# First four row gathers of a mixture-of-experts stage: offsets read from the full index table

## The chip, the cores and the metric

The kernel runs on one core of a Trainium2 chip. The metric is the device time of one execution in microseconds (us). A core has a matrix engine (TensorE, "PE" in the profile, with its weight loads as "PEld"), VectorE ("DVE"), ScalarE ("ACT"), GpSimd ("POOL") and SyncE ("SP"); each runs its own list of instructions in order, and they wait for each other by semaphores. A "q" behind an engine's name (POOLq) is its sequencer: register, branch and semaphore instructions, which aren't counted as busy time.

## The reference

Two residual blocks stand behind each other on `x` of 4 x 256 tokens x 256 features: a gated attention block and a gated mixture of experts. Only the second one touches the change:

```
def _moe(x, gate_w, gate_up_proj, down_proj, shared_gate_w, shared_up_w, shared_down_w):
    scores = jax.nn.softmax(xf @ gate_w.T, axis=-1)
    topk_w, topk_idx = jax.lax.top_k(scores, K)          # K = 6 of E = 64 experts
    ...
    buf_tok = jnp.full((E, CAP), T, jnp.int32).at[sorted_e, pos].set(sorted_tok, mode='drop')
    buf_w = jnp.zeros((E, CAP), x.dtype).at[sorted_e, pos].set(sorted_w, mode='drop')
    xp = jnp.concatenate([xf, jnp.zeros((1, h), x.dtype)], axis=0)
    gx = xp[buf_tok]                                     # CAP = 64 rows for each expert
    gu = jnp.einsum('ech,ehi->eci', gx, gate_up_proj)
    g, u = jnp.split(gu, 2, axis=-1)
    hid = jax.nn.silu(g) * u
    eo = jnp.einsum('eci,eih->ech', hid, down_proj) * buf_w[..., None]
    routed = jnp.zeros((T + 1, h), x.dtype).at[buf_tok.reshape(-1)].add(eo.reshape(-1, h))[:T]
    shared = jax.nn.silu(xf @ shared_gate_w.T) * (xf @ shared_up_w.T) @ shared_down_w.T
    return (routed + shared).reshape(b, s, h)
```

## The kernel before

Each engine has its instruction list written out by hand; there is no scheduler. The attention block takes about the first 630 us. Then comes the expert stage:

- The normed tokens and their expert scores are stored as rows of 322 numbers in a table in memory, `rows_dram` (the store is counted on the semaphore `rows_stored`).
- TensorE computes the shared expert, while VectorE finds the first 64 tokens of each expert by rounds of "take the eight largest, then strike them out". The result, `tok`, is turned by TensorE (L1703) into `work_ps`, of 128 slots x 32 pairs of experts.
- VectorE copies this twice: into `idx_all` (L1302, cast to integers, 128 x 32) and into `tok_slot` (L1303). Either copy adds one to the semaphore `idx_ready`.
- From then on the experts are worked off in 32 pairs, two experts with 64 slots each filling the 128 partitions. GpSimd gathers the pair's 128 rows from `rows_dram` into one of four buffers of `gx` (RING = 4) with an indirect DMA, whose 128 offsets come from a column of a tile in on-chip memory. TensorE transposes the rows (L1711), multiplies them by the up weights (L1721), transposes the hidden values (L1737), multiplies by the down weights (L1743) and adds the result to `out_ps` by a one-hot matrix (L1729); ACT and VectorE do what lies between. The program of each engine does pairs 0 to 3 written out, then a hardware loop over groups of four, then the last four.

The gathers are issued by `gathers(it, first)` on GpSimd: once for group 0, then in a hardware loop for groups 1 to 7. In every call GpSimd first copies the four columns of the group out of `idx_all` into the small tile `idx_cur` (L629, semaphore `idx_copied`), as the loop's column number is a register. Then it issues four indirect DMAs (L638), with column u of `idx_cur` as offsets. In the loop it waits ahead of each gather until the buffer of `gx` is free again (`gxT_filled`, `w_slot_ready`). Each of these waits is followed by `pool.sem_inc(pool_turn, 1)`, which makes of the wait an instruction of the sequencer of its own; `pool_turn` itself is waited for by nobody. Ahead of group 0 GpSimd waits for `idx_ready` and `rows_stored`.

On TensorE, `pairs` transposes the rows of pair i+1 ahead of the up matmuls of pair i, so that the first up matmul comes behind the landing of gathers 0 and 1 (semaphores `gx_loaded[0]`, `gx_loaded[1]`). The expert weights of pairs 0 to 3 are loaded by SP long before; later ones are loaded when `down_done` tells that a buffer is free.

Of the kernel before, what the change touches and what calls it, by code (L numbers as in the profile page):

```python
# [5 lines left out]
def flamingo_kernel(nc: bass.Bass, t: dict, out: bass.AP):  # L6
# [26 lines left out]
    RING = 4  # L33
# [11 lines left out]
    with ctx:  # L45
# [3 lines left out]
        def sem(name):  # L49
            return ctx.enter_context(nc.semaphore(name))  # L50
# [87 lines left out]
        def sm(name, shape, dt=F32):  # L138
            return sb(name, shape, dt, of=ctx)
# [30 lines left out]
        idx_all = sm("idx_all", [P, NPAIR], mybir.dt.uint32)  # L170
        idx_cur = sm("idx_cur", [P, RING], mybir.dt.uint32)
# [28 lines left out]
        pool_turn = sem("pool_turn")  # L200
# [66 lines left out]
        idx_copied = sem("idx_copied")  # L267
# [223 lines left out]
        def _(pool):  # L491
# [132 lines left out]
            def gathers(it, first):  # L624
                if not first:
                    for u in range(RING):
                        pool.wait_ge(gx_loaded[u], it * 16)
                        pool.sem_inc(pool_turn, 1)
                nc.gpsimd.tensor_copy(idx_cur[:, :], idx_all[:, bass.ds(it * RING, RING)]).then_inc(idx_copied, 1)  # L629
                pool.wait_ge(idx_copied, it + 1)  # L630
                pool.sem_inc(pool_turn, 1)
                for u in range(RING):
                    if not first:
                        pool.wait_ge(gxT_filled, it * RING + (u - RING + 1))
                        pool.sem_inc(pool_turn, 1)
                        pool.wait_ge(w_slot_ready, it * RING + (u - RING + 1))
                        pool.sem_inc(pool_turn, 1)
                    nc.gpsimd.indirect_dma_start(gx[:, u, :], None, rows_dram[:, :],  # L638
                                                 bass.IndirectOffsetOnAxis(idx_cur[:, u:u + 1], 0)
                                                 ).then_inc(gx_loaded[u], 16)  # L640

            gathers(0, True)
            with pool.Fori(1, NIT) as it:
                gathers(it, False)
# [1150 lines left out]
```

## Time and profile before

| | us |
|---|---|
| median of three runs | 809.79 (809.17 to 809.99) |
| profiled execution, its own time | 810.1 |
| span of the profile, from first to last instruction | 808.3 |
| PE busy in the span | 724.2 (90%) |
| DVE busy | 607.9 (75%) |
| ACT busy | 466.1 (58%) |
| POOL busy | 458.4 (57%) |
| mean granted TensorE clock | 0.967 of full speed |

The span leaves out 1.8 us of the profiled execution's own time. Busy shares are means over stages with different limits; the change concerns a few us near 665 us of the span, so what counts is which wait ends last there.

### The profile page before, as it was taken

How to read it: one execution, taken by the hardware profiler on the slowest of the kernel's cores; microseconds unless marked ns; L12 is line 12 of the kernel's file. 1: busy time of each engine (PE TensorE's matmuls, PEld its weight loads, DVE VectorE, ACT ScalarE, POOL GpSimd, SP SyncE). 2: the span in 40 equal slices, each digit the busy share in tenths (PEclk: the TensorE clock that was granted, in tenths of full speed). 3: DMA queues.
4: the chain of work that ended last, by engine and by line, in shares of the span. 5: the costliest groups of instructions: out<-in, count | busy, mean ns of one | idle time of the engine just before them, and what ended most of it. 6: DMA issues, size and time to landing. Idle time of an engine off the chain costs nothing.

```text
span 808.3 us, 15347 instructions
## 1 busy us (share of the span) xinstructions
PE 724.2 (90%) x4857; PEld 588.7 (73%) x4857; DVE 607.9 (75%) x1312; ACT 466.1 (58%) x1178; POOL 458.4 (57%) x592
## 2 busy tenths in 40 slices
PE   3548999899999989999998999998978788999996
PEld 2547778687888878888887788887766555777775
DVE  6866888788888878889886978988887673445544
ACT  3655767667686776768676776866654222222221
POOL 3464777666777766677775667676766223222220
PEclk9778999999999999999999999999999796999999
DMA  5320000101000010000001010000001104666661
GB/s 184 96 67 1 27 28 1 40 30 38 1 27 28 1 54 27 27 2 27 28 1 53 2 34 1 27 1 2 1 13 48 64 3 119 196 194 189 196 187 53
DMA packets 44478, 42.74 MB, mean 53 GB/s; under 512 B 3717, under 2 KB 43386, under 8 KB 44410
## 3 DMA queue, kind: packets, MB, share of 16 engines
q1 hardware_dynamic: 42874, 36.62, 14.9%
q0 software_dynamic: 1536, 5.28, 2.4%
q8 instruction: 35, 0.57, 0.3%
q14 instruction: 33, 0.27, 0.1%
HBM read 39.52 MB, written 2.37 MB: 52 GB/s over the span
## 4 chain that ended last, share of the span: by engine, by line
PE 61%; DVE 20%; issue 6%; ACT 6%; POOL 4%; SPq 2%; DMA 1%; POOLq 0%; DVEq 0%; ACTq 0%
PE out_ps L1729 9%; PE proj_ps L1465 6%; PE s_ps L1509 6%; PE pT_ps L1518 5%; PE proj_ps L1450 5%; DVE q_tok L1088 5%; PE aux_ps L1479 4%; PE aux_ps L1528 4%; PE aux_ps L1542 4%; PE proj_ps L1441 4%; PE work_ps L1721 3%; POOL rstd L529 3%; DVE pT_sb L1113 3%; DVE ss L1068 2%; PE work_ps L1743 2%
## 5 line engine op out<-in xcount | busy, mean ns | idle before, releaser
L544 POOL TENSOR_SCALAR p_sb<-p_sb,psum_row 128x256 f32<-128x256 f32 x256 | 125.1, 504 | 66.9 <-DVE psum_row L1107 65.7
L798 ACT ACTIVATE p_sb<-s_ps,negmax 128x256 f32<-128x256 f32 x256 | 118.2, 472 | 64.9 <-DVE negmax L1102 63.8
L1528 PE MATMUL aux_ps<-pT_sb,v_sb 128*128 128x512 f32 x256 | 120.7, 593 | 3.7 <-DVE pT_sb L1113 3.7
L1113 DVE COPY pT_sb<-pT_ps 128x512 f32<-128x512 f32 x128 | 87.7, 686 | 44.2 <-PE pT_ps L1518 43.8
L1509 PE MATMUL s_ps<-kT,qT 128*128 128x256 f32 x768 | 112.2, 289 | 8.3 <-DVE qT L1098 6.1
L551 POOL TENSOR_TENSOR y_bf<-y_bf,mg_bf 128x512 bf16<-128x512 bf16 x64 | 85.8, 1341 | 58.8 <-DVE mg_bf L1125 58.8
L1509 PEld LDWEIGHTS s_ps<-kT,qT 128*128 128x128 f32 x768 | 97.6, 190 | 18.4 <-issue 18.4
L1102 DVE TENSOR_REDUCE negmax<-s_ps 128x2 f32<-128x512 f32 x128 | 86.5, 683 | 5.9 <-PE s_ps L1509 5.6
L529 POOL TENSOR_TENSOR rstd<-var,minus_half 128x8 f32<-128x8 f32 (+1 forms) x64 | 86.6, 1353 | 5.5 <-POOL var L525 0.4
L554 POOL TENSOR_TENSOR catq<-y_bf,mg_bf 128x512 fp32r<-128x512 bf16 x64 | 79.5, 1242 | 5.0
L1729 PE MATMUL out_ps<-eo,onehot 128*128 128x256 f32 x512 | 74.4, 298 | 0.6 <-ACT eo L908 0.6
L1542 PE MATMUL aux_ps<-wpT,catq 128*128 128x256 f32 x512 | 69.1, 288 | 5.9 <-DVE wkvT L1019 4.8
L1518 PE MATMUL pT_ps<-ident,p_sb 128*128 128x128 f32 x512 | 72.9, 276 | 0.9 <-POOL p_sb L544 0.7
L1465 PE MATMUL proj_ps<-wqT,xq 128*128 128x256 f32 x512 | 69.6, 291 | 4.5 <-DVE k_tok L1077 4.5
L1729 PEld LDWEIGHTS out_ps<-eo,onehot 128*128 128x128 f32 x512 | 66.4, 194 | 9.9 <-issue 8.6
L638 POOL DMA_INDIRECT gx<-rows_dram,idx_cur x32 | 33.0, 1031 | 69.4 <-DVE w_slot L1312 60.0
L1465 PEld LDWEIGHTS proj_ps<-wqT,xq 128*128 128x128 f32 x512 | 66.2, 198 | 4.9 <-DVE wqT L1030 4.7
L1528 PEld LDWEIGHTS aux_ps<-pT_sb,v_sb 128*128 128x128 f32 x256 | 44.0, 190 | 35.1 <-issue 35.1
L1542 PEld LDWEIGHTS aux_ps<-wpT,catq 128*128 128x128 f32 x512 | 63.2, 190 | 6.8 <-DVE wkvT L1019 5.5
L1068 DVE TENSOR_REDUCE ss<-sq 128x8 f32<-128x1024 f32 (+1 forms) x64 | 60.5, 945 | 7.7 <-ACT sq L733 3.9
L1518 PEld LDWEIGHTS pT_ps<-ident,p_sb 128*128 128x128 f32 x512 | 60.5, 142 | 6.6 <-POOL p_sb L544 2.5
L908 ACT ACTIVATE eo<-work_ps,w_slot 128x256 fp32r<-128x256 f32 x32 | 15.1, 473 | 82.9 <-PE work_ps L1743 82.9
(180 smaller groups left out, 1406.8 us busy)
## 6 DMA issues: line engine op xcount, KB each, us to landing
w_up_a<-in_L_ffn_gate_up_proj SPq DMA_DIRECT2D x16, 384.0 KB, 3.6
w_up_b<-in_L_ffn_gate_up_proj SPq DMA_DIRECT2D x16, 384.0 KB, 3.5
wp_raw<-in_L_xattn_wproj SPq DMA_DIRECT2D x16, 256.0 KB, 2.9
w_down_a<-in_L_ffn_down_proj SPq DMA_DIRECT2D x16, 192.0 KB, 3.6
w_down_b<-in_L_ffn_down_proj SPq DMA_DIRECT2D x16, 192.0 KB, 3.6
w_raw<-in_L_xattn_w_kv_x SPq DMA_DIRECT2D x8, 256.0 KB, 4.1
w_raw<-in_L_xattn_wq SPq DMA_DIRECT2D x7, 256.0 KB, 2.7
w_raw<-in_L_xattn_wqx SPq DMA_DIRECT2D x7, 256.0 KB, 3.0
```

The lines of the kernel that those rows point to most:

```text
L529: nc.gpsimd.tensor_tensor(rstd[:, at], var8[:, at], minus_half[:, 0:w], ALU.pow).then_inc(rstd_ready, 1)
L544: ins = nc.gpsimd.tensor_scalar(p_sb[:, r, st, :], p_sb[:, r, st, :], rsum[:, r, st:st + 1], 1.0, ALU.mult, ALU.mult)
L551: nc.gpsimd.tensor_tensor(yc_bf[:, ty, :], yc_bf[:, ty, :], mg_bf[:, ty, :], ALU.add).then_inc(catq_ready, 1)
L798: ins = nc.scalar.activation(p_sb[:, r, st, :], s_ps[:, r % 2, st, :], ACT.Exp, bias=negmax[:, r, st:st + 1], accum_out=psum_row[:, r, st: ...
L1102: nc.vector.tensor_reduce(negmax[:, r, :], s_ps[:, r % 2, :, :], AX.X, ALU.max, negate=True).then_inc(max_ready, 1)
L1113: nc.vector.tensor_copy(pT_sb[:, r // 2, r % 2, :, :], pT_ps[:, r % 2, :, :]).then_inc(pT_ready, 1)
L1465: ins = nc.tensor.matmul(proj_ps[:, t, x * 256:(x + 1) * 256], xq[:, s.b, 3 * x, c, t * P:(t + 1) * P], wqT[:, s.gi, part, c, x * 256:(x + ...
L1509: ins = nc.tensor.matmul(s_ps[:, k % 2, st, :], qT[:, a, ty, h, st * P:(st + 1) * P], kT[:, b, ty, s.gi, :], start=(i == 0), stop=(i == 2))
L1518: ins = nc.tensor.transpose(pT_ps[:, r % 2, tt, st * P:(st + 1) * P], p_sb[:, r, st, tt * P:(tt + 1) * P], ident[:, :])
L1528: ins = nc.tensor.matmul(aux_ps[:, f.bank, :], v_sb[:, (2 * s.n + tt) % VRING, ty, s.gi, :], pT_sb[:, ty, :, tt, :], start=(tt == 0), stop ...
L1542: ins = nc.tensor.matmul(aux_ps[:, f.bank, tt * H:(tt + 1) * H], catq[:, s.gi, blk, tt * P:(tt + 1) * P], wpT[:, s.gi, part, blk, :], star ...
L1729: ins = nc.tensor.matmul(out_ps[:, n, :], onehot[:, u % 2, n * P:(n + 1) * P], eo[:, part, :], start=False, stop=False, skip_group_check=True)
```

## The change

In group 0 the copy into `idx_cur` and the wait for it are dropped; the four gathers of group 0 take column u of `idx_all` itself (columns 0 to 3 of the table are those of group 0). In the loop all stays, but the value that `idx_copied` is waited for is one lower, since one copy less was made.

```diff
@@ -626,9 +626,10 @@
                     for u in range(RING):
                         pool.wait_ge(gx_loaded[u], it * 16)
                         pool.sem_inc(pool_turn, 1)
-                nc.gpsimd.tensor_copy(idx_cur[:, :], idx_all[:, bass.ds(it * RING, RING)]).then_inc(idx_copied, 1)
-                pool.wait_ge(idx_copied, it + 1)
-                pool.sem_inc(pool_turn, 1)
+                    nc.gpsimd.tensor_copy(idx_cur[:, :], idx_all[:, bass.ds(it * RING, RING)]).then_inc(idx_copied, 1)
+                    pool.wait_ge(idx_copied, it)
+                    pool.sem_inc(pool_turn, 1)
+                idx = idx_all if first else idx_cur
                 for u in range(RING):
                     if not first:
                         pool.wait_ge(gxT_filled, it * RING + (u - RING + 1))
@@ -636,7 +637,7 @@
                         pool.wait_ge(w_slot_ready, it * RING + (u - RING + 1))
                         pool.sem_inc(pool_turn, 1)
                     nc.gpsimd.indirect_dma_start(gx[:, u, :], None, rows_dram[:, :],
-                                                 bass.IndirectOffsetOnAxis(idx_cur[:, u:u + 1], 0)
+                                                 bass.IndirectOffsetOnAxis(idx[:, u:u + 1], 0)
                                                  ).then_inc(gx_loaded[u], 16)
```

The first place is GpSimd's list at group 0, behind the eight products of the shared expert (`s_act`), as a difference from the kernel before (-) to the changed one (+):

```order
 L614 TENSOR_TENSOR s_act<-s_up,sg_act 128x192 [waits shared_T_filled,shared_silu_ready] x6
-L629 COPY idx_cur<-idx_all 128x4 [waits rows_stored,idx_ready]
-L638 DMA gx<-rows_dram,idx_cur 128x322 [waits idx_copied]
-L638 DMA gx<-rows_dram,idx_cur 128x322 x3
-L643 UNCONDITIONAL_BRANCH
-L643 ISA
+L639 DMA gx<-rows_dram,idx_all 128x322 [waits rows_stored,idx_ready]
+L639 DMA gx<-rows_dram,idx_all 128x322 x3
+L644 UNCONDITIONAL_BRANCH
+L644 ISA
```

The copy is gone, and the first gather now has the waits that the copy had, with no sequencer instruction between the wait for `idx_ready` and the gather. The second place is the head of GpSimd's loop over groups 1 to 7, before:

```order
L629 ISA [waits gx_loaded0,gx_loaded1,gx_loaded2,gx_loaded3]
L629 COPY idx_cur<-idx_all 128x4
L630 REGISTER_ALU
L634 REGISTER_ALU [waits idx_copied]
L638 DMA gx<-rows_dram,idx_cur 128x322 [waits gxT_filled,w_slot_ready]
```

and in the changed kernel:

```order
L629 ISA [waits gx_loaded0,gx_loaded1,gx_loaded2,gx_loaded3]
L629 COPY idx_cur<-idx_all 128x4
L635 REGISTER_ALU [waits idx_copied]
L639 DMA gx<-rows_dram,idx_cur 128x322 [waits gxT_filled,w_slot_ready]
L635 REGISTER_ALU
```

One register addition (`it + 1`) has left the loop; the copy stays there, behind the same four waits.

## Rows read from the trace of the kernel before

**Rows 1.** The chain that ended last: start us, us, what it was.

```profile
663.87 0.20 DVE idx_all L1302
664.07 0.06 issue
...
664.36 0.88 issue
665.25 1.17 POOL gx L638
...
666.78 2.97 DMA gx<-rows_dram,idx_cur
...
669.85 0.66 PE work_ps L1711 x2
```

**Rows 2.** Timeline of PE: start, duration, line, operation, count, idle before and releaser.

```profile
663.52 0.30 PE L1703 MATMUL work_ps<-pick,tok 64*64 64x32 f32 x4
668.63 0.66 PE L1711 MATMUL work_ps<-ident,gx 128*128 128x128 f32 x2 [4.80 <-DMA gx<-rows_dram,idx_cur]
...
704.89 0.44 PE L1711 MATMUL work_ps<-ident,gx 128*128 128x128 f32 x2
```

**Rows 3.** Timeline of POOL: the copy, and some of its gathers.

```profile
664.13 0.18 POOL L629 COPY idx_cur<-idx_all 128x4 uint32<-128x4 uint32 x1 [3.79 <-DVE idx_all L1302]
665.25 1.23 POOL L638 DMA_INDIRECT gx<-rows_dram,idx_cur  x1 [0.93 <-POOL idx_cur L629]
666.78 0.95 POOL L638 DMA_INDIRECT gx<-rows_dram,idx_cur  x1 [0.30 <-issue]
...
683.20 1.50 POOL L638 DMA_INDIRECT gx<-rows_dram,idx_cur  x1 [5.61 <-DVE w_slot L1312]
...
692.15 1.22 POOL L638 DMA_INDIRECT gx<-rows_dram,idx_cur  x1 [1.05 <-issue]
...
699.07 0.94 POOL L638 DMA_INDIRECT gx<-rows_dram,idx_cur  x1 [3.02 <-DVE w_slot L1312]
...
782.37 0.95 POOL L638 DMA_INDIRECT gx<-rows_dram,idx_cur  x1 [3.02 <-DVE w_slot L1312]
```

**Rows 4.** Timeline of DVE at the same places.

```profile
663.98 0.18 DVE L1303 COPY tok_slot<-work_ps 128x32 f32<-128x32 f32 x1
...
683.84 0.74 DVE L1325 TENSOR_SCALAR onehot<-iota_t,tok_slot 128x1024 fp32r<-128x1024 f32 x1
...
697.98 0.30 DVE L1312 TENSOR_SCALAR w_slot<-gx 64x1 f32 x2
```

**Rows 5.** Views of lines 638, 637, 643: us and times; or ns min/median/max, first to last.

```profile
  DVE w_slot L1312: 60.0, 21
...
  PE work_ps L1711: 5.4, 2
...
L637 POOLq EVENT_SEMAPHORE  x28: 17/17/17, 673.0 to 781.6; - x28
...
L643 POOLq ALU_OP  x7: 32/32/32, 687.0 to 782.2; - x7
```

**Rows 6.** Stretches: window, us, PE busy (instructions), granted clock, DMA share, GB/s.

```profile
663.80:668.60 4.80, 0.03 (x2) 0.80 0.18 43
668.60:673.50 4.90, 3.27 (x15) 0.50 0.33 94
673.50:680.60 7.10, 7.10 (x33) 0.52 0.44 132
680.60:684.50 3.90, 3.90 (x33) 1.00 0.45 132
```

**Rows 7.** Two earlier waits of PE, each with a stretch behind it.

```profile
559.51 0.95 PE L1509 MATMUL s_ps<-kT,qT 128*128 128x256 f32 x6 [2.41 <-DVE qT L1098]
...
561.00:564.30 3.30, 3.30 (x18) 0.50 0.00 0
...
595.30 0.95 PE L1509 MATMUL s_ps<-kT,qT 128*128 128x256 f32 x6 [2.15 <-DVE qT L1098]
...
595.30:602.00 6.70, 6.70 (x54) 1.00 0.00 1
```

## The prediction

> **What bounds the kernel now.** I read the chain that ended last first, at the seam between the routing and the expert pairs. There it leaves TensorE: the index cast on VectorE ends at 664.07, GpSimd's copy starts 0.06 later and takes 0.18, and the first gather begins at 665.25, after 0.88 us in which the profile shows no wait [rows 1, 3]. The second gather follows, its data land 2.97 us after its start, and only then does TensorE go on with L1711. So the reader is to see a chain of small steps on which every other engine hangs. The timeline of TensorE says the same from the other side: it ends L1703 at 663.82, sits idle for 4.80 us and is released by the landing of a gather [rows 2]. Behind this seam TensorE is the bound again: a stretch of 3.90 us holds 3.90 us of its work [rows 6]. The view of line 638 shows that gathers hold TensorE up only at this place: two waits of L1711 for a gather, 5.4 us together [rows 5]. In the loop the gather of 692.15 fills the buffer that L1711 reads at 704.89 [rows 2, 3].
>
> **What the change removes.** One copy, the wait for it, and a sequencer instruction, all between 664.07 and 665.25, that is 1.18 us of the chain. What it puts there is the same gather behind the wait for the cast. The price hangs on one unknown: how long after 664.07 does a gather start that carries the wait itself? No row of before shows one. The code makes every wait ahead of a gather an instruction of its own, and the gather comes behind it. The bounds:
>
> - As late as the gathers in the loop. L1312 ends at 698.28 and the gather that it lets go starts at 699.07, which is 0.79 later [rows 3, 4]. The start is then 664.86, and the gain 1.18 - 0.79 = 0.39.
> - As soon as the copy, which had the same waits: 0.06 [rows 1, 3]. The gain is 1.12.
> - Between: gathers that stand in the queue behind each other begin 0.30 after the end of the one before [rows 3]. The gain is 1.18 - 0.30 = 0.88.
> - The 0.79 can be parted at the last gather of the loop. The wait instruction L637 is at 781.6, the sequencer is at L643, behind the gather, at 782.2, and the gather starts at 782.37 [rows 3, 5]. So some 0.6 are the sequencer's work on the gather and 0.2 the start on GpSimd.
>
> I take 0.2, and with it a gain of 1.18 - 0.2 = 0.98, rounded to 1.0. The reason: GpSimd has stood idle for 3.79 us when the cast lets the copy go [rows 3], so the 0.6 can be spent then, if an instruction's wait comes behind the sequencer's part. The copy with its 0.06 shows that for a copy it does.
>
> On that point a rule of the Trainium skill speaks (Perfetto Trace Analysis, section "DMA Instruction — SWDGE (GPSIMD)"): a GpSimd DMA is decoded and pushed into a wait queue first, waits for its semaphores there, and moves on to the cores when they are satisfied. By that rule the 0.6 lies ahead of the release and the sum is near 1.0; by the row with 0.79 alone it would be 0.39. No row here shows a gather of that form, so the trace neither agrees nor disagrees yet.
>
> **What else moves.** The gather's own duration I leave at 1.23 [rows 3], although most others take 0.94 or 0.95. VectorE rests from 664.16 on [rows 4], so its work isn't the reason as it may be at 683.20, where a gather of 1.50 has the 0.74 of the one-hot build inside it. The first gather of the program is simply slower here, and I see no reason in the change why it should not stay so. The offsets are the same four bytes in each partition, from a wider tile: nothing is added. The second gather starts 1.53 after the first, and what follows it is timed by the landings. `tok_slot` is there at 664.16 and the weights of the first pairs long before, so nothing else can become the last wait of pair 0. In the loop one register addition of a few hundredths of a us goes; it lies under the 12.7 us between gather and use (704.89 - 692.15), so it counts for nothing, and so would its return. The waits in the loop and those of SP follow `down_done`, `gx_loaded` and the like, so all of it moves ahead together, to the end.
>
> **TensorE's clock** can give something back. The granted clock drops from full (2.4 GHz) to half (1.2 GHz) during the 4.80 us of idleness, and comes back at the end of 673.50 to 680.60 [rows 6]. A pair's round takes 7.10 us there and 3.90 at full clock, so a round at half clock costs 3.2 us more. With the wait at 3.8 us instead of 4.80, will the clock still fall? It did after a wait of 2.41, where the matmuls from 561.0 to 564.3 ran at half clock, and did not after 2.15 [rows 7]. A wait of 3.8 is well above both, so I keep the drop as it is and move it with the work.
>
> **The sum.** 810.1 - 1.0 = 809.1 for the profiled execution. This execution was 0.31 above the median of the three runs, so on that scale it is 809.79 - 1.0 = 808.8. That is 0.12% less, inside the 0.2% (1.62 us) that a measurement of this kernel can about tell from no change; the three runs themselves spread over 0.82.
>
> **The rivals.**
>
> 1. The gather starts 0.79 after the release after all, because the sequencer works on a gather only once its wait is over. For it: every gather behind a wait of the loop does (21 were released by L1312 [rows 5]). Against it: there the wait is an instruction ahead. Gain 0.39: 809.4.
> 2. The start is early, but the clock rises at the same moment as now, while the work has moved 1.0 ahead. Then 1.0 us more of work is done at half clock, which at full clock would take 1.0 x 3.90 / 7.10 = 0.55; 0.45 is given back, and 0.55 stays: 809.2. What speaks against it is only that the drop may just as well move.
> 3. The first gather also loses its extra 0.28 (1.23 to 0.95), as the copy ahead of it is what makes it slow: 1.26 in all, 808.5. For it: the gather of 692.15, behind a copy too, takes 1.22. Against it: the gather of 683.20 is long without a copy.
> 4. The shorter wait or another order of work lets the clock rise half a round (3.5 us) earlier: another 1.6, with the 1.0 that is 807.2, faster by more than can be mistaken. For it: TensorE is 100% busy from 673.50 on. Against it: it stays at half clock for nearly all of these 7.10 us.
> 5. The other side: the clock rises one round later, at about 686 instead of 680, so that the pair behind runs at half clock too. The price is 3.2, less the 1.0 gained: 812.0, slower. It decides from where the 1.0 is used up: 1.0 / 0.45 = 2.2 us more at half clock. Against it: the work in front of the rise is the same, in the same order.
> 6. The copy wasn't the delay at all, and the first gather's 0.88 is a preparation that starts when the cast is done and takes as long as both: 809.8. Against it: in the queue a gather starts 0.30 behind the one before, so 0.88 isn't what every gather needs.
>
> **How the numbers follow.** Forecast 0.45; rival 1: 0.22; 2: 0.12; 3: 0.09; 4: 0.06; 5: 0.04; 6: 0.02. The cases with gains between 0.4 and 1.3 hold 0.88. With the spread of the runs around them, the range from 807.9 to 809.9 takes in the forecast and rivals 1, 2, 3 and 6 and leaves out 4 and 5 with their 0.10, and the tails. Faster by over 0.2% (below 808.17): rival 4 with 0.06, and 0.06 from the lower tails of the forecast and of rival 3, together 0.12. Slower: rival 5, 0.04. The rest, 0.84, is within 0.2%.
>
> **What would show it.** In the changed kernel's timeline, the cast still ends near 664.07, and the next instruction of POOL is a gather from `idx_all`. Its start tells the unknown: 664.2 to 664.4 for the forecast, 664.9 for rival 1. The idle time of TensorE ahead of L1711 should read about 3.8 instead of 4.80 (4.4 by rival 1, 3.5 by rival 3). The gather's duration, 1.23 or 0.95, parts rival 3. The stretch at half clock should begin and end near 666 and 679; an end at 680 speaks for rival 2, and at 675.5 or 686 for 4 and 5. The rounds from there on should take 3.9 to 4.0 as now. I'm wrong if the gather starts later than 665.25, or if the half clock's length changes by over 2 us.

## The result, and the profile after

Over 22 runs each, the changed kernel takes 807.83 us in the median (805.8 to 809.28) and the kernel before 809.16 (807.65 to 809.99). The ratio is 0.998 with a 95% interval of 0.9974 to 0.9986, that is 1.1 to 2.1 us less. The forecast was 808.8 with a range from 807.9 to 809.9. The direction was right, but the time lies 0.07 below the range, and the gain of 1.0 us lies just outside the interval. The profiled execution took 808.39 us, with a span of 806.6.

The step itself came close to the forecast. GpSimd's timeline of the changed kernel (start, duration, engine, line, operation, then the idle time before and its releaser; its lines are one higher than before behind the copy of L629):

```profile
663.59 1.22 POOL L639 DMA_INDIRECT gx<-rows_dram,idx_all  x1 [4.03 <-DVE tok_slot L1304]
665.12 0.95 POOL L639 DMA_INDIRECT gx<-rows_dram,idx_all  x1 [0.31 <-issue]
```

VectorE's timeline at the same place:

```profile
663.10 0.19 DVE L1303 CAST idx_all<-work_ps 128x32 uint32<-128x32 f32 x1 [0.74 <-PE work_ps L1704]
663.20 0.18 DVE L1304 COPY tok_slot<-work_ps 128x32 f32<-128x32 f32 x1
```

And TensorE's:

```profile
662.75 0.30 PE L1704 MATMUL work_ps<-pick,tok 64*64 64x32 f32 x4
667.00 0.66 PE L1712 MATMUL work_ps<-ident,gx 128*128 128x128 f32 x2 [3.95 <-DMA gx<-rows_dram,idx_all]
```

The cast ends at 663.29 and the gather starts 0.30 later, instead of 1.18 [rows 1]. It still takes 1.22, against 1.23 [rows 3]. TensorE's wait is 3.95 us, against 4.80 [rows 2]: 0.85 less. The view of GpSimd names the copy of `tok_slot` as the gather's releaser, but the kernel waits there for one count of `idx_ready`, which the cast gives. The chain shows why the start is early. Its columns are start, us, what:

```profile
663.34 0.03 POOLq L644
...
663.45 0.14 issue
663.59 3.27 DMA gx<-rows_dram,idx_all
```

L644 belongs to GpSimd's sequencer and stands behind all four gathers. It first runs 0.05 us after the cast, before the copy of `tok_slot` ends (663.38) and before the first gather has begun, so the sequencer was done with all four gathers by then. In the kernel before, the sequencer came to that line (L643 there) only behind the work of the first gather:

```profile
666.45 0.05 POOLq L643
```

Behind the seam the stretches are those of before, moved (window, us, PE busy, granted clock, DMA share, GB/s):

```profile
667.00:671.80 4.80, 3.25 (x13) 0.50 0.30 89
671.80:678.90 7.10, 7.05 (x33) 0.52 0.45 133
678.90:682.80 3.90, 3.90 (x33) 1.00 0.47 131
```

They answer to the last three of [rows 6], with the same clock and, to 0.1 us, the same lengths. From the first L1712 to the end of the span are 139.60 us, against 139.67 before. So in these two traces the seam gives 0.86 of the 1.7 us by which the spans differ (808.3 and 806.6). Most of the rest, 0.77, lies ahead of the change: L1704 starts at 662.75, where L1703 started at 663.52 [rows 2], though up to there both kernels do the same. What differs there is the granted clock. It is 0.88 before and 0.86 after in the first 100 us, and 0.84 before and 0.89 after in the 32 us up to 662 (columns as above; the first two lines are from before, the last two from after):

```profile
0.00:100.00 100.00, 61.80 (x352) 0.88 0.25 76
630.00:662.00 32.00, 28.14 (x116) 0.84 0.12 42
0.00:100.00 100.00, 62.08 (x358) 0.86 0.24 76
630.00:662.00 32.00, 26.77 (x115) 0.89 0.12 42
```

So the profile left one question: is the gain the seam's 0.86 and the rest chance, or does the clock give something of its own?

### The profile page after: what moved, and what is told of

Its sections match the earlier page's. It is cut to its first block, busy times and chain, and to the rows that moved or that the text cites. A ratio compares the mean times of both kernels' runs of the same rounds, so it can differ in the third digit from the quotient of the medians.

```text
span 806.6 us, 15338 instructions
## 1 busy us (share of the span) xinstructions
PE 722.1 (90%) x4857; PEld 587.1 (73%) x4857; DVE 607.9 (75%) x1312; ACT 466.6 (58%) x1178; POOL 457.7 (57%) x591
## 4 chain that ended last, share of the span: by engine, by line
PE 62%; DVE 19%; issue 6%; ACT 5%; POOL 4%; SPq 2%; DMA 1%; POOLq 0%; DVEq 0%; ACTq 0%
PE out_ps L1730 9%; PE proj_ps L1466 7%; PE s_ps L1510 6%; PE proj_ps L1451 6%; PE pT_ps L1519 5%; PE aux_ps L1543 5%; DVE q_tok L1089 5%; PE aux_ps L1529 5%; PE aux_ps L1480 4%; PE proj_ps L1442 4%; PE work_ps L1722 3%; POOL rstd L529 3%; PE work_ps L1744 2%; DVE ss L1069 2%; DVE pT_sb L1114 2%
## 5 line engine op out<-in xcount | busy, mean ns | idle before, releaser
L639 POOL DMA_INDIRECT gx<-rows_dram,idx_cur x28 | 28.2, 1006 | 68.1 <-DVE w_slot L1313 59.9
```

## The experiments

The traces of all twelve runs, with the two above, each read at the same points (us, from start to start where no end is named; "first gx" is the first transposition of gathered rows, L1711 before; the last column is good to 0.05, as the spans are given to 0.1):

| trace | cast's end to first gather | L1703 to first gx | first gx to the end |
|---|---|---|---|
| before | 1.18 | 5.11 | 139.67 |
| before, 2nd | 1.18 | 5.07 | 139.59 |
| before, 3rd | 1.18 | 5.15 | 139.30 |
| changed | 0.30 | 4.25 | 139.60 |
| changed, 2nd | 0.30 | 4.19 | 139.74 |
| changed, 3rd | 0.31 | 4.21 | 138.53 |
| changed, 4th | 0.30 | 4.24 | 139.61 |
| wait apart | 0.97 | 4.85 | 138.29 |
| gather ahead | 0.27 | 3.94 | 138.32 |
| before, filled long | 1.18 | 8.06 | 135.61 |
| changed, filled long | 0.30 | 6.35 | 135.59 |
| before, filled short | 1.18 | 5.12 | 135.46 |
| changed, filled short | 0.30 | 4.26 | 135.42 |
| changed, filled, gather ahead | 0.27 | 3.91 | 135.49 |

### Both kernels again

The kernels are those of before and after, without an edit. The second trace of before:

> The kernel before, unchanged, as a control, and to see the granted clock of its single runs, which the runs of before don't list. Every theory: no difference from before, within 0.1%, some 809.2 us. Theory A (the gather starts 0.9 us earlier, and on top the shorter wait of TensorE leaves less work at half clock in part of the executions) expects a mean granted clock below the 0.970 that the runs of the changed kernel show, about 0.968, and hardly a run at 0.975. Theory B (the gain is the 0.9 us alone, and what was measured above it is chance) expects the same spread of clocks as in the changed kernel.

Median 809.05 us over 11 runs, ratio to before 0.9997 (0.9988 to 1.0006). The third:

> The kernel before again, as the control of the two runs ahead of it and for a third trace. No difference from before. From the first L1711 to the end 138.3 or 139.6: if the short stretch shows here too, it isn't the change that makes it.

809.28 us over 11 runs, ratio 1.0006 (0.9994 to 1.0018). The changed kernel a second, third and fourth time:

> The changed kernel, unchanged, to see how well its gain repeats. Theory A: 1.3 to 1.7 us less than before in the mean again, with some runs near 805.8 us at a granted clock of 0.975. Theory B: 0.9 us less, and no such group of runs.

808.58 us over 11 runs, ratio 0.999 (0.9981 to 0.9999): a mean gain of 0.75 us, with no run near 805.8.

> The changed kernel once more, as its gain was 1.7 us in the mean in the first comparison and 0.7 us in the second. Theory B (0.86 us in the chain, the rest is where the clock's stretches happen to lie in the runs of a comparison): the mean over all comparisons moves towards 0.9, this one 0.3 to 1.5. Theory A (something over 0.86 is the kernel's own, by less work at half clock): this one again 1.3 to 1.7. In its trace: start of the gather 0.30 after the cast, L1703 to the first L1712 4.2 in either case.

808.13 us over 11 runs, ratio 0.9985 (0.9976 to 0.9994).

> The same kernel again, for a second trace and more runs; as the run ahead of it. The two traces tell how far the place of the clock's rise moves for one and the same kernel: the time from the first L1712 to the end is 138.3 where the half-clock stretch is short (as in the traces of own_wait and prime), 139.6 to 139.7 where it is long.

808.17 us over 12 runs, ratio 0.9983 (0.9971 to 0.9994).

Two things follow. First, the single comparison swings: its gain was 1.7, 0.75, 1.2 and 1.3 us in the mean. All 56 runs of the changed kernel have a mean of 807.95, and the 104 runs of the kernel before whose clock is listed 809.27. That is 1.32 us less, 1.01 to 1.63 at 95% if every run counts as independent. Theory A's 1.3 to 1.7 fits that, and theory B, 0.86 and no more, lies just outside. But the gains of the single comparisons are each uncertain by some 0.5 us and lie up to 0.9 apart; the 0.75 of the second alone agrees with theory B. So theory A is the likelier one, and theory B isn't excluded.

Second, the runs list the granted clock. Time at half clock, as 2 x (1 - clock) x span, is 48.6 us in the mean for the changed kernel and 50.5 for the one before, 1.85 less (0.4 to 3.3 at 95%). Up to 0.86 of that can be the waiting that fell away, in which half clock costs nothing. If the other 1.0 were work, then by [rows 6] a us of work at half clock loses 1 - 3.90 / 7.10 = 0.45, so that would be 0.45 us, and 0.86 + 0.45 = 1.31 comes close to the 1.32. This is an estimate, and the closeness is partly luck: the 1.85 is known only to 1.4 either way, and the last us of each span lie at half clock behind all of TensorE's work, 1.7 us in the first trace of the changed kernel and 3.1 in its third, which costs nothing. Among runs of the same granted clock, the changed kernel is 0.8 to 1.0 us faster, by how they are weighted; that doesn't tell the theories apart. Of its runs, 4 of 56 show a clock of 0.975, and none of the 104 of before.

The traces show how such a run looks. Stretches of the third trace of the changed kernel, from the first L1712 on:

```profile
666.60:671.50 4.90, 3.26 (x13) 0.50 0.34 95
671.50:675.80 4.30, 4.28 (x19) 0.51 0.43 111
675.80:679.80 4.00, 4.00 (x33) 1.00 0.46 128
```

The work and its order are those of the first trace, and so is the wait ahead (4.21 from L1704 to L1712). But the clock rises at 675.8, 9.1 us after the first L1712, instead of 11.6 us after it. The first L1712 to the end takes 138.53 instead of 139.60. The short form shows in one of four traces of the changed kernel and in none of three of the kernel before. That is too few to call the share of it the kernel's own, and the clocks of the 160 runs only lean the same way.

### The wait as an instruction of its own

```diff
             pool.wait_ge(idx_ready, 1)
             pool.wait_ge(rows_stored, 32)
+            pool.sem_inc(pool_turn, 1)
```

> The changed kernel, but with a sequencer instruction between the wait for the index cast and the first gather, so that the gather no longer carries the wait itself. Theory S (the 0.9 us are mostly the sequencer's work on a gather, which the change lets happen ahead of the cast): the gather starts 0.8 to 0.9 us after the cast instead of 0.30, the time from L1703 to the end grows by 0.5 to 0.6 us over the changed kernel's 143.9, and the gain over before falls to 0.3 to 0.4 us. Theory K (the copy itself is what the gather waited for; who carries the wait is indifferent): the start stays at 0.30 and the gain at 0.85.

Median 809.42 us over 11 runs, ratio to before 1.0004 (0.9995 to 1.0013). GpSimd's timeline:

```profile
665.07 1.23 POOL L640 DMA_INDIRECT gx<-rows_dram,idx_all  x1 [4.69 <-DVE tok_slot L1305]
666.60 0.95 POOL L640 DMA_INDIRECT gx<-rows_dram,idx_all  x1 [0.30 <-issue]
```

VectorE's:

```profile
663.91 0.19 DVE L1304 CAST idx_all<-work_ps 128x32 uint32<-128x32 f32 x1 [0.74 <-PE work_ps L1705]
```

The cast ends at 664.10 and the gather starts 0.97 later. Without any copy, one instruction between wait and gather brings back 0.67 of the 0.88 that the change gained. Theory S holds and theory K falls; the delay is somewhat longer than S had said (0.8 to 0.9). Of the seam's gain 0.26 should be left (5.11 - 4.85), and the whole time, as long as before, can neither show nor exclude that. The stretch at half clock was short in this trace too, with a wait hardly below that of before:

```profile
668.40:673.30 4.90, 3.29 (x15) 0.50 0.32 92
673.30:677.00 3.70, 3.70 (x17) 0.51 0.33 72
677.00:681.00 4.00, 4.00 (x33) 1.00 0.60 174
```

So a short stretch doesn't need a much shorter wait. What goes with it is read at the end of the next experiment.

### A gather ahead of the first one

```diff
+            nc.gpsimd.memset(idx_cur[:, :], 0).then_inc(primed, 1)
+            pool.wait_ge(primed, 1)
+            nc.gpsimd.indirect_dma_start(gx[:, 0, 0:H], None, t["x"].rearrange("b s h -> (b s) h"),
+                                         bass.IndirectOffsetOnAxis(idx_cur[:, 0:1], 0)).then_inc(primed_dma, 16)
...
             pool.wait_ge(rows_stored, 32)
+            pool.wait_ge(primed_dma, 16)
```

> The changed kernel with one extra gather, of rows of the input that nobody reads, while GpSimd is idle some 20 us earlier, so that the first gather of the table isn't the first of the program. Theory F (the first gather takes 1.22 instead of 0.95 us because it is the first): it takes 0.95, the second gather starts 0.28 earlier, and L1703 to the end is 143.6. Theory G (it is long because products ran ahead of it on GpSimd): it still takes 1.22, and L1703 to the end is 143.9. The whole time: within 0.3 us of the changed kernel in either case.

Median 807.75 us over 9 runs, ratio to before 0.9977 (0.9968 to 0.9987). GpSimd's timeline:

```profile
637.67 1.22 POOL L614 DMA_INDIRECT gx<-in_x,idx_cur  x1 [0.30 <-POOL idx_cur L612]
...
660.17 0.59 POOL L621 TENSOR_TENSOR s_act<-s_up,sg_act 128x192 f32<-128x192 f32 x1 [2.27 <-ACT sg_act L907]
664.76 0.99 POOL L647 DMA_INDIRECT gx<-rows_dram,idx_all  x1 [4.00 <-DVE tok_slot L1312]
```

Now the extra gather takes 1.22, and the one that was first takes 0.99, though eight products ran on GpSimd between them. So the long duration belongs to the first gather of the program, theory F, and not to the products just before it. The wait, L1703 to the first gx, falls to 3.94. From L1703 to the end are 142.3 us and not the 143.6 of the expectation, as the half-clock stretch happened to be short.

The nine traces without filling show what goes with a short stretch: how late in the wait the clock falls. These are the waits from L1703's end to the first gx, in the first traces of before and of the changed kernel, in the third of the changed kernel, and with the wait apart (window, us, PE busy, granted clock, DMA share, GB/s):

```profile
663.82:668.63 4.81, 0.01 (x1) 0.80 0.19 45
663.05:667.00 3.95, 0.00 (x1) 0.74 0.25 59
662.76:666.67 3.91, 0.00 (x1) 0.85 0.22 53
663.86:668.41 4.55, 0.01 (x2) 0.81 0.20 49
```

A mean clock of 0.80 in 4.81 us means 2 x 0.20 x 4.81 = 1.9 us at half clock ahead of the first gx. Read in finer windows, that part is 1.91, 2.06 and 2.70 us in the three traces of before, 2.06, 1.73, 1.16 and 2.10 in the four of the changed kernel, 1.70 with the wait apart and 1.47 here. The stretch behind it was short after 1.16, 1.47 and 1.70, and long after 1.73 to 2.70. In all nine the clock fell between 1.8 and 2.9 us after the end of L1703. In the wait of before, 4.8 us, that leaves at least 1.9 at half clock, and all three stretches are long; in the changed kernel's 3.9 it leaves 1.0 to 2.1, and both forms can come. So this speaks for theory A. It is worked out from nine traces, two of which differ by only 0.03 across the border; no run sets the moment of the fall, so it isn't shown.

### TensorE's wait filled with work

```diff
+            def fill(bank, width, count):
+                for _ in range(count):
+                    nc.tensor.matmul(work_ps[:, bank, 0:width], ident[:, :], hxT[:, 0, 0:width], start=True, stop=True)
+
+            fill(2, 512, 7)                                  # 9 in the kernel before
             pe.wait_ge(idx_ready, 2)
             transpose_gx(0, 0, 0)
+            fill(2, 512, 1)
             pairs(0, "first")
```

One more `fill(2, 512, 1)` stands behind `up` of pair 0 and one `fill(3, 256, 1)` behind its `transpose_hid`. No result of these matmuls is read.

> The kernel before, with extra matmuls whose results nobody reads: nine of 128x512 in TensorE's wait for the first gathers, and three smaller gaps of pair 0 filled. The extra work lies within the 4.8 us of waiting, so it delays nothing by more than 0.5 us. If TensorE's clock then stays at full speed, pair 0 and pair 1 lose their half-clock price, some 4 us: about 805. If the clock falls in spite of it: 809 to 809.7.

Median 807.88 us over 12 runs, ratio to before 0.9987 (0.9978 to 0.9996).

> The changed kernel with the same filling, seven matmuls in its wait of 3.95 us. With the clock at full speed in both filled kernels, the difference between them shows the chain alone. Theories A and B: 0.9 us less than the filled kernel before, some 804 us. Theory C (the whole 1.3 to 1.7 us lies in the chain behind the gather, the clock has no part): 1.3 to 1.7 us less than the filled kernel before. If the clock falls in spite of the filling, the pair tells nothing.

806.66 us over 8 runs, ratio 0.9968 (0.9958 to 0.9979). The clock stayed up, but the filling was too long, and neither kernel reached the 804 to 805 us expected. The timeline of the filled kernel before:

```profile
662.46 7.99 PE L1771 MATMUL work_ps<-hxT,ident 128*128 128x512 f32 x18
670.29 0.38 PE L1711 MATMUL work_ps<-ident,gx 128*128 128x128 f32 x2
```

The nine matmuls are 18 instructions and take 7.99 us, 0.89 each, where I had taken nine to fit into 4.8 us. They held back the first L1711 by some 3 us, and the kernel still gained. Filled to fit, with 5 and 4 matmuls, and with widths of 256, 256 and 128 for the three short ones:

> The kernel before with a filling of TensorE's wait that fits: five extra matmuls of 128x512 (0.89 us each, as the long filling showed) and three short ones in the gaps of pair 0, results unread. The clock stays at full speed there. L1703 to the first L1711 stays at 5.1, and from there to the end 135.6 instead of 139.6: 4 us less than before, some 805 us.

805.93 us over 6 runs, ratio to before 0.996 (0.9945 to 0.9976).

> The changed kernel with a filling that fits its shorter wait, four matmuls and the three short ones. L1703 to the first L1712 stays at 4.25, then 135.6 to the end: 804 us, the fastest so far. Theory B (the chain's 0.85 us is all that the change gives; what is above or below it comes from the clock in stretches ahead of the change): 0.85 less than the filled kernel before, from L1703 to the end, and in the mean 0.6 to 1.1. Theory A (the shorter wait also leaves less work at half clock): the same 0.85 here, but a difference of the unfilled kernels that stays near 1.5.

805.04 us over 6 runs, ratio 0.9952 (0.9936 to 0.9968). TensorE's timeline in it:

```profile
663.06 3.70 PE L1772 MATMUL work_ps<-hxT,ident 128*128 128x512 f32 x8
667.08 0.41 PE L1712 MATMUL work_ps<-ident,gx 128*128 128x128 f32 x2 [0.32 <-DMA gx<-rows_dram,idx_all]
```

Its stretches:

```profile
663.00:667.00 4.00, 3.76 (x12) 1.00 0.20 50
667.00:670.70 3.70, 3.26 (x20) 1.00 0.44 124
670.70:674.60 3.90, 3.90 (x31) 1.00 0.48 143
```

The clock is full throughout, and pair 1 takes 3.90 us where it took 7.10 [rows 6]. From the first gx to the end are 135.42 us: half clock behind this one wait costs 4.2 us in the long form, and 3.1 in the short one (138.53). With the clock out of the way, the two filled kernels differ by 0.86 in the wait and by 0.04 behind it, no more than the rounding. That shows the seam's part by itself, and theory C, which put the whole gain there, falls. Their means differ by 0.8 us, but with six runs each that is uncertain by more than itself, so it doesn't tell theory A from B. The spans gained somewhat more than the whole times: they are 803.7 and 802.9 us in the mean, against 807.5 for the kernel before in the same comparison. In these two kernels' runs the device time exceeds the span by 1.8 to 3.1 us, in all runs without filling by 1.8 or 1.9; what lies in it no trace shows.

Last, both additions together:

> The changed kernel with both additions, the extra gather ahead and the filling of TensorE's wait (four matmuls and three short ones). First gather 0.97, L1703 to the first L1712 3.95, from there to the end 135.4: 0.3 us less than the filled changed kernel, some 804 us in the mean, the fastest of all. If the two additions disturb each other, it is no faster than the filled changed kernel.

805.74 us over 5 runs, ratio 0.9958 (0.9945 to 0.9971). The gather took 0.99 and the wait was 3.91, close to what was expected (0.97 and 3.95), and its trace has the shortest span of all, 801.9 us. In the runs it can't be told from the filled kernel without the gather ahead, and the 804 us that were expected aren't reached. Either beats both kernels by 2 to 4 us.

## Why the prediction was wrong

**The start of the gather.** I took 0.2 us after the cast, it is 0.30: the price of the row that I had put "between". So the seam gives 0.88 and not 0.98. The mechanism holds, as the wait apart shows (0.97): the sequencer's work on a gather moved ahead of the cast. The rule of the Trainium skill that I weighed (Perfetto Trace Analysis, section "DMA Instruction — SWDGE (GPSIMD)": decoded and pushed first, then waiting) agrees with the 0.30 of a gather that carries its wait. One reading of the chain was loose: TensorE took up L1711 at 668.63, with the first gather's rows [rows 2], and the second gather set only the next pair of transpositions.

**What else moves.** Right: the gather's 1.22, the second 1.53 behind it, the wait of 3.95 (forecast 3.8), the rounds of 3.9, and nothing new that waits. The gather's extra 0.28 was real, but rival 3's reason was not: it belongs to the first gather of this program. Why the gather of 692.15 takes 1.22 stays open.

**TensorE's clock.** "I keep the drop as it is and move it with the work": this step failed, as it took one form of the drop for the only one. It holds for the first trace, where the half-clock stretch ended at 678.6 as forecast (679), but not for every execution: the same kernel shows the rise 9.1 or 11.6 us after the first gx, and in nine traces this went with how late in the wait the clock fell. Rival 4 had the early rise and a chance of 0.06; it comes in a part of the executions, and is worth 1.1 us there, not 1.6. That it comes more often in the changed kernel than before is likely by the traces and the listed clocks, and not shown.

**The sum.** "On that scale it is 809.79 - 1.0 = 808.8": this step failed too, and by more. The median of three runs stood for the kernel before, and over 22 runs it is 809.16, 0.63 lower. So 0.63 of the 0.97 by which the forecast missed (808.8 against 807.83) is its starting point, and 0.34 its gain, 1.33 by the medians instead of 1.0. How much of the 0.34 is chance stays open: over all 56 runs of the changed kernel the median is 808.16, inside the range. The range failed with it: I took a spread of 0.82 from three runs, where the runs of one kernel reach from 807.4 to 811.8. A part of that lies ahead of the change, where the granted clock differs from trace to trace: the same work up to L1703 took from 662.23 to 663.86 us in the traces here (without those with the gather ahead).

**The rivals.** Rivals 1, 5 and 6 fell by the first trace. The delay of rival 1 is real, but only where a separate wait stands ahead. Rival 2 didn't show: the stretch at half clock kept its length in that trace, and where it changed, it became shorter.

## What to carry to other kernels

In this kernel a gather whose wait is a separate instruction starts 0.97 us after its release, and one that carries the wait itself 0.3 us after it. On a seam where all engines wait for the first gather, let it carry its wait and read its offsets where they already are. Before forecasting a tenth of a per cent, take many runs of the kernel before, and ask whether TensorE's wait could be filled: here the clock behind the wait cost 3.1 to 4.2 us, and the wait's shortening itself brought 0.86.

## What the runs showed of the hardware

- A gather on GpSimd starts 0.27 to 0.31 us after the release of a wait that it carries, 0.97 after it with one sequencer instruction between, and 1.18 with a copy between.
- The first gather of this program takes 1.22 to 1.23 us, the same gather 0.99 with another one 27 us ahead of it, and the next three 0.94 or 0.95.
- A fp32 matmul of 128x512 shows as two instructions and takes 0.89 us at full clock (nine in 7.99 us).
- Of one and the same kernel, the half-clock stretch behind the wait lasted from 665.5 to 675.8 in one trace and from 664.9 to 678.6 in another. In nine traces it was the short one where 1.16 to 1.70 us lay between the clock's fall and the first gx, and the long one where 1.73 to 2.70 did.
